# Nine expert tiles run during the routing of the last row tiles, in a graph layer with a routed mixture of experts

## The chip, the core and the metric

The kernel runs on one NeuronCore of one Trainium2 chip: TensorE (PE) multiplies, VectorE (DVE) and ScalarE (ACT) do elementwise work, GpSimd (POOL) and SyncE (SP) mostly issue transfers. The metric is the time of one execution on the device, in microseconds; lower is better.

## The reference

2048 nodes with 128 features pass a graph layer and then a routed feed-forward layer with 16 experts of hidden size 256, each row going to its two best experts:

```python
adj = adj + eye; dinv = adj.sum(1) ** -0.5              # adj is 2048 x 2048, f32
x = x + (dinv[:, None] * adj * dinv[None, :]) @ (layernorm(x) @ W.T + b)
r = layernorm(x)
top_probs, top_idx = top_k(softmax(r @ gate_w + gate_b), 2)   # then divided by their sum
hidden = silu(r @ w1[e]) * (r @ w2[e])                  # for every expert e
x = x + sum_e(dispatch[:, e] * (hidden @ w3[e]))
```

## The kernel before

**First stage.** `adj` comes in 16 row tiles of 1 MB (`load_rows`, four buffers `a_rows`). POOL adds the unit diagonal (`add_diag`, L448), TensorE turns each tile into two 1024-wide halves (L575), ScalarE copies them to `adjT` (L822), and the rows are summed by VectorE (L922), for tiles 0, 1, 5 and 10 by ScalarE (`ACT_SUMS`). POOL takes the root of the degrees (`take_root`, L453), VectorE scales the rows of the support (L940, `scaled`). A load waits for the transposes and the sum of the tile four before it. TensorE accumulates the first four row tiles on the way (`eager`, L583).

**Gather and routing.** The other 12 row tiles are gathered from `adjT` (`gather`, L614), 16 products for each. Row tiles are routed in nine groups, seven of two tiles and the last two (7 and 8) of one. For each group VectorE mixes the result into `x_mid` and takes its moments (`mix`, L982 to L995), POOL takes the root (`group_root`, L481), VectorE writes each normalised row twice into `rows` (`fill_rows`, L1006), TensorE turns it and makes the logits (`turn_rows` L635, `logits` L649), VectorE chooses two experts and their weights (`choose`, L1019 to L1049; ScalarE has the exponential between), TensorE counts the ranks (`ranks`, L662 to L668), VectorE makes the slots (`place`, L1055 and L1060), and POOL sends the rows to their slots in `x_sorted` in HBM, one indirect transfer for each row tile and choice, 32 in all (`send_rows`, L490). The order of these pieces on each engine is written out by hand. In the gaps the expert weights are split in a high part (ScalarE, L870) and a low part, the difference (L338), which is taken for 10 experts by VectorE and for 6 by POOL.

**Table.** Each expert has a region of rows in `x_sorted`. When all groups have been chosen, TensorE counts the members of each expert (L738) and VectorE works out in a chain (L1114 to L1135) which rows and which weights each of the 47 expert tiles takes. SP and TensorE read this `table` into registers (L321). SP waits for the sends of the last four groups (L387) and then loads the tiles (L392), into 12 buffers `xg`.

**Experts.** TensorE's loop goes over `s`: it transposes tile `s` (L779), multiplies tile `s-1` with both weight parts (L793 to L795), transposes the hidden rows of tile `s-3` (L761) and makes the output of tile `s-4` (L772). ScalarE copies the turned tile (L880), takes silu (L884) and copies the turned hidden rows (L888). VectorE takes the remainder of the turned tile (L1141), multiplies the hidden rows (L1146) and weighs the output (L1155). POOL sends each output tile to `y_tokens` (L522), from four buffers `y_out`. In the end SP reads `y_tokens` back in five parts (L402), VectorE adds them to `x_mid`, SP stores.

All engines run their instructions in order; a wait holds whatever is written behind it on that engine.

Of the kernel before, what the change touches and what calls it, by code (L numbers as in the profile page):

```python
# [44 lines left out]
P = 128  # L45
# [4 lines left out]
def graph_moe(nc, x, adj, w_gnn, b_gnn, gate_w, gate_b, w1, w2, w3, out):  # L50
# [5 lines left out]
    XRING = 12  # L56
    BATCH = 4
# [7 lines left out]
    ACT_SUMS = (0, 1, 5, 10)  # L65
# [10 lines left out]
    NG = len(GROUP)  # L76

# [7 lines left out]
    with ExitStack() as ctx:  # L85
# [33 lines left out]
        tile_row = sb("tile_row", [NTP, 1])  # L119
        dest = sb("dest", [P, NT, TOPK], I32)  # L120
# [15 lines left out]
        var = sb("var", [P, 2])  # L136
# [3 lines left out]
        gap = sb("gap", [P, 2])  # L140
        e_gap = sb("e_gap", [P, 2])
# [22 lines left out]
        table = sb("table", [1, 2 * NTP], I32)  # L164
# [43 lines left out]
        y_out = over([RING, D], "p (u n) -> p u n", u=RING)  # L208
# [40 lines left out]
        dest_ready = sem("dest_ready")  # L249
# [5 lines left out]
        pick_step = sem("pick_step")  # L255
        member_ready = sem("member_ready")
# [9 lines left out]
        tab_psum = sem("tab_psum")  # L266
        table_ready = sem("table_ready")
        w_loaded = [sem(f"w_loaded{i}") for i in range(len(W_STAGE))]
        high_ready = sem("high_ready")
        low_dve = sem("low_dve")  # L270
        low_pool = sem("low_pool")
# [11 lines left out]
        y_sent = [sem(f"y_sent{i}") for i in range(RING)]  # L283
# [5 lines left out]
        NCONST = 15  # L289
# [19 lines left out]
        class Entries:  # L309
# [7 lines left out]
            def load(self, batch):  # L317
                first = batch * BATCH
                n = min(BATCH, NTILE - first)
                regs = self.regs[batch % len(self.regs)][:n]  # L320
                self.eng.load(regs, table[0:1, self.column + first:self.column + first + n])  # L321
                for i, reg in enumerate(regs):
                    self.values[first + i] = self.eng.snap(reg, min_val=0, max_val=self.most)

# [9 lines left out]
        def take_low(eng, tensor_tensor, e, done):  # L334
            eng.wait_ge(high_ready, e + 1)
            low = slice(e * WROW + LOW, e * WROW + LOW + BANK)
            high = slice(e * WROW + HIGH, e * WROW + HIGH + BANK)
            tensor_tensor(w_parts[:, low], w_raw[:, low], w_parts[:, high].bitcast(F32), ALU.subtract).then_inc(done, 1)  # L338
# [4 lines left out]
        def _(sp):  # L343
# [38 lines left out]
            sp.wait_ge(table_ready, 1)  # L382
            first_row_of = Entries(sp, 0, 2, NULL_ROW)
            first_row_of.load(0)
            sp.wait_ge(pads_sent, 16 * (E + 1))
            for g in range(NG - RING, NG):
                sp.wait_ge(rows_sent[g % RING], sent(g))  # L387
            for t in range(NTILE):
                if t >= XRING:

                    sp.wait_ge(y_sent[(t - XRING) % RING], 16 * ((t - XRING) // RING + 1))
                sp.dma_start(xg[:, t % XRING, :],  # L392
                             x_sorted[bass.ds(first_row_of.values[t], P), :]).then_inc(xg_loaded[t % XRING], 16)
                if t % BATCH == 0 and t + BATCH < NTILE:
# [3 lines left out]
            for u in range(RING):  # L398
                sp.wait_ge(y_sent[u], 16 * len(range(u, NTILE, RING)))
# [10 lines left out]
        def _(pool):  # L410
# [19 lines left out]
            nc.gpsimd.iota(tile_row[:], pattern=[[0, 1]], base=0, channel_multiplier=P, **exact).then_inc(consts, 1)  # L430
            nc.gpsimd.iota(dest[:], pattern=[[TOPK * P, NT], [1, TOPK]], base=0, channel_multiplier=TOPK).then_inc(consts, 1)
# [26 lines left out]
            for g in range(1, NXG):  # L458
                x_root(g)
            for k in range(1, 5):  # L460
                add_diag(k)
            for c in range(NPAIR):
                take_root(c)
                for k in range(2 * c + 5, min(2 * c + 7, NT)):
                    add_diag(k)

# [719 lines left out]
```

## Time and profile before

| | us |
|---|---|
| median of 3 runs | 228.4 |
| lowest and highest | 227.16, 230.99 |
| the profiled execution | 229.83 |
| its span | 228.1 |

| engine | busy us | share of the span |
|---|---|---|
| PE | 191.4 | 84% |
| PEld | 166.3 | 73% |
| DVE | 146.2 | 64% |
| POOL | 115.6 | 51% |
| ACT | 100.8 | 44% |

The span runs from the first to the last instruction of one profiled execution. PEld is the weight load of TensorE, which overlaps with its matmuls. A wait is put down to what ended it. The granted clock is TensorE's, as a share of 2.4 GHz; 0.5 is its lower level of 1.2 GHz. Idle time counts only where the chain of work passes through it.

### The profile page before, as it was taken

The page shows a single profiled execution, that of the slowest core. Times are in us where ns is not written, and L with a number is a line of the kernel's source. Part 1 is how long each engine was busy: PE and PEld are TensorE (multiplying, and loading weights), DVE is VectorE, ACT ScalarE, POOL GpSimd, SP SyncE. Part 2 cuts the span into 40 slices and gives each one's busy share as a digit, 9 for nine tenths or more (in the row PEclk, how much of TensorE's full clock was granted, in tenths as well). Part 3 has the DMA queues.
Part 4 walks back from the last instruction along what each step waited for, and adds up shares of the span by engine and source line. Part 5 has one row for each costly group of instructions (what it writes and reads, how often), then busy time and mean ns, then how long its engine had stood idle before and what let it go on. Part 6 is the DMA issues. An engine that isn't in the chain of part 4 may idle for free.

```text
span 228.1 us, 4282 instructions
## 1 busy us (share of the span) xinstructions
PE 191.4 (84%) x1349; PEld 166.3 (73%) x1349; DVE 146.2 (64%) x503; ACT 100.8 (44%) x235; POOL 115.6 (51%) x149
## 2 busy tenths in 40 slices
PE   6699989999899999989796437999999999999100
PEld 6499867777589999979785335888888888887000
DVE  2677964949917785787977832566666666665045
ACT  2199786886310173241011202666666666665000
POOL 4451122221131477767687791266666666666400
PEclk9999999999999999999998575899999999999955
DMA  6998888798929954731011103123323223210098
GB/s 233 368 399 295 300 305 325 267 402 270 160 26 303 317 167 152 239 118 38 12 48 38 47 23 95 47 72 91 82 85 101 77 71 87 70 47 0 2 303 249
DMA packets 29178, 36.11 MB, mean 158 GB/s; under 512 B 3400, under 2 KB 26066, under 8 KB 27108
## 3 DMA queue, kind: packets, MB, share of 16 engines
q1 hardware_dynamic: 26336, 31.53, 43.9%
q0 software_dynamic: 2528, 4.24, 5.6%
q8 instruction: 11, 0.18, 0.3%
q10 hardware_dynamic: 292, 0.07, 0.2%
q14 instruction: 11, 0.09, 0.1%
HBM read 29.42 MB, written 7.39 MB: 161 GB/s over the span
## 4 chain that ended last, share of the span: by engine, by line
PE 61%; DMA 14%; DVE 13%; POOL 5%; issue 3%; SPq 1%; ACT 0%; POOLq 0%; DVEq 0%
PE two_banks L614 12%; PE bank L772 9%; DVE row_sum L922 6%; DMA a_rows<-in_adj 5%; PE two_banks L793 5%; PE two_banks L795 5%; PE two_banks L794 5%; PE two_banks L575 5%; PE bank L761 5%; POOL x_sorted L490 3%; PE bank L614 3%; DMA adjT<-y_tokens 3%; DMA x_mid<-in_x 3%; PE two_banks L779 2%; PE bank L583 2%
## 5 line engine op out<-in xcount | busy, mean ns | idle before, releaser
L522 POOL DMA_INDIRECT y_tokens<-a_rows x47 | 45.6, 971 | 31.2 <-issue 22.2
L490 POOL DMA_INDIRECT x_sorted<-a_rows,slot x32 | 34.8, 1088 | 14.4 <-issue 7.6
L614 PE MATMUL two_banks<-scaled,adjT 128*128 128x128 f32 x320 | 40.3, 279 | 0.0
L614 PEld LDWEIGHTS two_banks<-scaled,adjT 128*128 128x128 f32 x320 | 37.4, 192 | 0.0
L1146 DVE TENSOR_TENSOR a_rows<-a_rows,two_banks 128x256 f32<-128x256 f32 x47 | 19.8, 421 | 26.6 <-ACT a_rows L884 26.6
L822 ACT COPY adjT<-two_banks 128x1024 f32<-128x1024 f32 x32 | 31.0, 1019 | 9.5 <-PE two_banks L575 9.5
L575 PEld LDWEIGHTS two_banks<-ident,a_rows 128*128 128x128 f32 x256 | 29.9, 146 | 7.0 <-issue 4.1
L575 PE MATMUL two_banks<-ident,a_rows 128*128 128x128 f32 x256 | 32.5, 283 | 2.1 <-ACT adjT L822 1.9
L772 PE MATMUL bank<-w_raw,a_rows 128*128 x188 | 28.8, 276 | 0.1
L884 ACT ACTIVATE a_rows<-two_banks 128x256 f32<-128x256 f32 x47 | 18.0, 383 | 22.6 <-PE two_banks L795 22.6
L922 DVE TENSOR_REDUCE row_sum<-a_rows 128x1 f32<-128x2048 f32 x12 | 27.4, 2280 | 0.0
L772 PEld LDWEIGHTS bank<-w_raw,a_rows 128*128 128x128 f32 x188 | 24.7, 191 | 0.3 <-issue 0.3
L448 POOL TENSOR_TENSOR a_rows<-a_rows,ident 128x128 f32<-128x128 f32 x16 | 7.3, 456 | 32.9 <-DMA a_rows<-in_adj 32.9
L793 PE MATMUL two_banks<-w_parts,xgT 128*128 x47 | 23.4, 498 | 0.0
L880 ACT CAST xgT<-two_banks 128x128 fp32r<-128x128 f32 x47 | 12.5, 266 | 17.1 <-PE two_banks L779 11.7
L795 PE MATMUL two_banks<-w_parts,xgT 128*128 x47 | 19.2, 409 | 0.0
L794 PE MATMUL two_banks<-w_parts,xgT 128*128 x47 | 19.1, 406 | 0.0
L761 PE MATMUL bank<-ident,a_rows 128*128 128x128 f32 x94 | 18.2, 276 | 0.3 <-DVE a_rows L1146 0.3
L761 PEld LDWEIGHTS bank<-ident,a_rows 128*128 128x128 f32 x94 | 13.3, 143 | 6.9 <-DVE a_rows L1146 0.6
L1141 DVE TENSOR_TENSOR xgT<-two_banks,xgT 128x128 fp32r<-128x128 f32 x47 | 13.7, 291 | 6.4 <-ACT xgT L880 6.4
L888 ACT COPY a_rows<-bank 128x256 f32<-128x256 f32 x47 | 17.3, 367 | 0.8 <-PE bank L761 0.7
L779 PE MATMUL two_banks<-ident,a_rows 128*128 128x128 f32 x47 | 13.5, 288 | 4.9 <-DMA a_rows<-x_sorted 4.9
(131 smaller groups left out, 294.2 us busy)
## 6 DMA issues: line engine op xcount, KB each, us to landing
a_rows<-in_adj SPq DMA_DIRECT2D x16, 1024.0 KB, 7.1
a_rows<-x_sorted SPq DMA_DIRECT2D x47, 65.0 KB, 1.8
w_raw<-in_L_ffn_w SPq DMA_DIRECT2D x6, 384.0 KB, 6.6
w_raw<-in_L_ffn_w SPq DMA_DIRECT2D x2, 768.0 KB, 6.1
adjT<-y_tokens SPq DMA_DIRECT2D x3, 512.0 KB, 5.2
x_sorted<-pad SPq DMA_DIRECT2D x17, 65.0 KB, 5.8
x_mid<-in_x SPq DMA_DIRECT2D x4, 256.0 KB, 6.0
w_raw<-in_L_ffn_w SPq DMA_DIRECT2D x2, 512.0 KB, 4.7
```

The costliest lines, as they stand in the source:

```text
L490: nc.gpsimd.indirect_dma_start(x_sorted, bass.IndirectOffsetOnAxis(ap=slot[:, u, k, t:t + 1], axis=0), rows[:, u, t, k, :], None).then_inc ...
L522: nc.gpsimd.indirect_dma_start(y_tokens, bass.IndirectOffsetOnAxis(ap=xg[:, t % XRING, D + 1:ROW].bitcast(U32), axis=0), y_out[:, u, :], N ...
L575: mm = nc.tensor.transpose(two_banks[n % 2][:, j * P:(j + 1) * P], a_rows[:, u, at:at + P], ident[:])
L614: mm = nc.tensor.matmul(acc_bank(g)[:, t * D:(t + 1) * D], blocks[:, first + t, j, :], scaled[:, j, :], start=j == 0, stop=j == NT - 1)
L761: mm = nc.tensor.transpose(bank[4 + t % 2][:, c * P:(c + 1) * P], hid[:, t % 2, c * P:(c + 1) * P], ident[:])
L772: mm = nc.tensor.matmul(bank[6 + t % 2][:, 0:D], hidT[:, t % 2, c * P:(c + 1) * P], w_raw[:, bass.ds(weights_of.values[t] + (W3 + c * D), D)],
L793: nc.tensor.matmul(bank[2 + t % 2][:], xgT[:, 0, t % 2, :], high, start=True, stop=False)
L794: nc.tensor.matmul(bank[2 + t % 2][:], xgT[:, 0, t % 2, :], low, start=False, stop=False)
L795: nc.tensor.matmul(bank[2 + t % 2][:], xgT[:, 1, t % 2, :], high, start=False, stop=True).then_inc(h_psum, 1)
L822: nc.scalar.copy(adjT[:, k * N + h * HALF:k * N + (h + 1) * HALF], two_banks[n % 2][:]).then_inc(copied, 1)
L922: nc.vector.tensor_reduce(row_sum[:, k:k + 1], a_rows[:, k % RING, :], AX_X, ALU.add).then_inc(summed_dve, 1)
L1146: nc.vector.tensor_tensor(hid[:, t % 2, :], sil[:, t % 2, :], bank[2 + t % 2][:, HID:BANK], ALU.mult).then_inc(hid_ready, 1)
```

## The change

The tiles are listed twice. After the sixth group (12 row tiles) has been chosen, the first nine expert tiles (`EARLY = 9`) are listed from the members so far: only full tiles of 128 rows, counted with a shift of the counts without rounding up. SP loads them when the 24 sends of these six groups have landed, and TensorE, ScalarE and VectorE work on them between the pieces of the routing of the last four row tiles. The second list has the other 38 tiles, made from all counts less the tiles taken (`minus_taken`). Its tiles can overlap rows of early tiles, so SP overwrites the last two words of the early tiles' rows in `x_sorted` with weight 0 and a slot that is not written (`taken_marked`), nine small transfers, before any late load. The number of tiles stays 47.

```diff
+            sp.wait_ge(early_ready, 1)
+            for batch in range(EARLY // BATCH):
+                first_row_of.load(batch)
             sp.wait_ge(pads_sent, 16 * (E + 1))
-            for g in range(NG - RING, NG):
+            for g in range(EARLY_GROUPS - RING, EARLY_GROUPS):
                 sp.wait_ge(rows_sent[g % RING], sent(g))
-            for t in range(NTILE):
+            for t in range(EARLY):
+                load_tile(t)
+            for t in range(EARLY):
+                sp.wait_ge(xg_loaded[t], 16)
+                sp.dma_start(x_sorted[bass.ds(first_row_of.values[t], P), D:ROW],
+                             pad[:, D:ROW]).then_inc(taken_marked, 16)
+            sp.wait_ge(table_ready, 1)
+            first_row_of.load(EARLY // BATCH)
+            sp.wait_ge(taken_marked, 16 * EARLY)
+            for g in range(EARLY_GROUPS, NG):
+                sp.wait_ge(rows_sent[g % RING], sent(g))
+            for t in range(EARLY, NTILE):
+                load_tile(t)
```

Further: `XRING` goes from 12 to 16, the output buffers from 4 to 8 (`YRING`), a register load from 4 to 3 tiles (`BATCH`). POOL takes no low parts of weights any more; VectorE takes all 16, in runs of up to three:

```diff
-        POOL_LOW = (0, 1, 2, E - 3, E - 2, E - 1)
-        DVE_LOW = [e for e in range(E) if e not in POOL_LOW]
+            best_two(2)
+            low_parts(1)
+            low_parts(1)
+            low_parts(1)
+            choose(2)
```

VectorE fills each row once and ScalarE copies the twin; the choosing is cut in three (`best_two`, `choose`, `gates`), with the weights behind the membership; for groups 7 and 8 POOL takes the power of e in place of ScalarE's exponential. The logits move to bank 3, the early tiles' outputs all go to bank 7, and in an expert step the output of tile `s-4` is written ahead of the transposes of tile `s-3`:

```diff
+            def expert_step(s):
+                if 0 <= s - 4 < NTILE:
+                    t = s - 4
+                    pe.wait_ge(hidT_ready, t + 1)
+                    busy = t if y_bank(t) is y_bank(t - 1) else t - 1
+                    if busy > 0:
+                        pe.wait_ge(y_ready, busy)
```

In the first stage `ACT_SUMS` goes from `(0, 1, 5, 10)` to `(0, 5, 9, 13)`, and the pieces are written out one by one on PE, ACT, DVE and POOL: TensorE turns tile 0 before the first support transposes, and `eager` has one product behind each tile instead of two behind every second.

TensorE before, at the end of the routing, from the ranks of group 8 to the first products of an expert tile (L532 are dummy products that keep the engine busy, L321 the register load):

```order
L666 MATMUL bank<-member,before 128x16
L738 MATMUL bank<-members,ones 48x16
L742 MATMUL bank<-ident,table_col 1x48 x2
L532 MATMUL bank<-ident 128x128 x8
L321 TENSOR_LOAD table
L323 ISA
L779 MATMUL two_banks<-ident,a_rows 128x128
L321 TENSOR_LOAD table
L323 ISA
L779 MATMUL two_banks<-ident,a_rows 128x128
```

TensorE in the changed kernel, from the logits of group 7 on (L816 is the transpose of an expert tile, L830 to L832 its products, L769 and L770 open the ranks of group 7):

```order
L756 MATMUL two_banks<-gate_sb,a_rows 128x16
L816 MATMUL two_banks<-ident,a_rows 128x128 x2
L337 TENSOR_LOAD table
L339 ISA
L830 ISA
L830 MATMUL two_banks<-w_parts,xgT 128x512
L831 ISA
L831 MATMUL two_banks<-w_parts,xgT 128x512
L832 MATMUL two_banks<-w_parts,xgT 128x512
L769 MATMUL bank<-region_bf,ones 128x16
L770 MATMUL bank<-members,ones 128x16
```

Two transposes and the products of tile 0 now stand ahead of the ranks of group 7; the ranks of group 8 stand behind the products of tile 3, and the dummy products are gone.

VectorE before, at the end of the table's chain, with its copy (L1135), five low parts and the first work on expert tiles:

```order
L1128 SCALAR_TENSOR_TENSOR picked_row,start_sum<-is_own,first_row 48x16
L1131 TENSOR_SCALAR start_row<-start_sum,tile_row 48x1
L1132 TENSOR_SCALAR table_col<-start_row,live 48x1
L1135 CAST table<-bank 1x96
L338 TENSOR_TENSOR w_parts<-w_raw,w_parts 128x512 x5
L1141 TENSOR_TENSOR xgT<-two_banks,xgT 128x128 x2
L1146 TENSOR_TENSOR a_rows<-a_rows,two_banks 128x256
```

VectorE in the changed kernel, from the placing of group 8 (L1274, L1279) into the chain of the late table (L1339 to L1345; L1375 is the weighed output, L1366 the hidden rows, L1361 the remainder of a turned tile):

```order
L1274 TENSOR_TENSOR picked<-chosen,bank 128x2x16
L1279 TENSOR_REDUCE slot<-picked 128x2
L1375 TENSOR_SCALAR a_rows<-bank,a_rows 128x128
L1366 TENSOR_TENSOR a_rows<-a_rows,bank 128x256
L1339 TENSOR_SCALAR cnt_up<-two_banks 48x16
L1340 TENSOR_TENSOR end_row<-two_banks,region_col 48x16
L1341 TENSOR_SCALAR tiles_i<-cnt_up 48x16
L1344 TENSOR_TENSOR tiles_f<-tiles_i,minus_taken 48x16
L1345 SCALAR_TENSOR_TENSOR upto<-tiles_f,zeros_e 48x16
L1301 TENSOR_TENSOR prior<-upto,tiles_f 48x16
L1302 TENSOR_SCALAR passed,n_passed<-upto,late_no 48x16
L1375 TENSOR_SCALAR a_rows<-bank,a_rows 128x128
```

Between the early table's copy and the late one's stand the choosing of groups 6, 7 and 8, seven remainders, six hidden products and three weighed outputs.

## Rows read from the trace of the kernel before

**Rows 1.** The page's first line.

```profile
span 228.1 us, 4282 instructions
```

**Rows 2.** Windows (from:to, length): busy us of PE, PEld, DVE, ACT, POOL; clock; DMA; GB/s.

```profile
60.50:121.50 61.00, 58.22 (x491) 53.12 (x491) 44.09 (x207) 14.12 (x42) 37.26 (x42) 1.00 0.49 138
121.50:138.78 17.28, 7.38 (x37) 5.74 (x38) 9.72 (x52) 2.51 (x7) 14.04 (x11) 0.66 0.14 43
138.78:144.87 6.09, 6.09 (x22) 4.87 (x23) 1.68 (x6) 2.20 (x8) 0.00 (x0) 0.55 0.42 99
144.87:206.62 61.75, 61.75 (x422) 54.34 (x421) 39.83 (x127) 38.34 (x127) 39.88 (x42) 1.00 0.26 73
```

**Rows 3.** The chain that ended last (start, us, what), 129 to 140 us.

```profile
129.97 5.23 DMA x_sorted<-a_rows,slot
...
135.47 0.35 SPq L392
...
135.86 0.31 SPq L321
...
136.83 1.90 DMA a_rows<-x_sorted
...
139.68 0.43 PE two_banks L793
```

**Rows 4.** Timeline of PE (start, us): the transposes of tiles 4, 9 and 46.

```profile
144.87 0.27 PE L779 MATMUL two_banks<-ident,a_rows 128*128 128x128 f32 x1
...
152.21 0.27 PE L779 MATMUL two_banks<-ident,a_rows 128*128 128x128 f32 x1
...
206.62 0.27 PE L779 MATMUL two_banks<-ident,a_rows 128*128 128x128 f32 x1
```

**Rows 5.** Timeline of POOL: two low parts, send 24 and the last send.

```profile
108.87 2.49 POOL L338 TENSOR_TENSOR w_parts<-w_raw,w_parts 128x512 fp32r<-128x512 f32 x2
...
118.02 0.95 POOL L490 DMA_INDIRECT x_sorted<-a_rows,slot  x1 [0.30 <-issue]
...
129.97 3.88 POOL L490 DMA_INDIRECT x_sorted<-a_rows,slot  x1 [0.31 <-issue]
```

**Rows 6.** Timeline of DVE beside them.

```profile
108.42 3.02 DVE L1027 TENSOR_TENSOR chosen<-iota_e,best_at 128x64 f32<-128x64 f32 x1
...
129.94 3.08 DVE L338 TENSOR_TENSOR w_parts<-w_raw,w_parts 128x512 fp32r<-128x512 f32 x5
```

**Rows 7.** The chain at the end of the first stage.

```profile
59.93 0.43 DVE scaled L940
...
60.50 1.95 PE bank L583 x4
```

**Rows 8.** Groups of instructions by line: busy us, mean ns; idle before them.

```profile
L522 POOL DMA_INDIRECT y_tokens<-a_rows x47 | 45.6, 971 | 31.2 <-issue 22.2 <-DVE a_rows L1155 9.0
L614 PE MATMUL two_banks<-scaled,adjT 128*128 128x128 f32 x320 | 40.3, 279 | 0.0
...
L1146 DVE TENSOR_TENSOR a_rows<-a_rows,two_banks 128x256 f32<-128x256 f32 x47 | 19.8, 421 | 26.6 <-ACT a_rows L884 26.6
...
L1155 DVE TENSOR_SCALAR a_rows<-bank,a_rows 128x128 f32<-128x128 f32 x47 | 16.2, 345 | 1.2 <-PE bank L772 1.2
...
L1141 DVE TENSOR_TENSOR xgT<-two_banks,xgT 128x128 fp32r<-128x128 f32 x47 | 13.7, 291 | 6.4 <-ACT xgT L880 6.4
...
L338 DVE TENSOR_TENSOR w_parts<-w_raw,w_parts 128x512 fp32r<-128x512 f32 x10 | 6.5, 678 | 0.0
```

**Rows 9.** Windows of DVE alone: choosing group 6; mix 8 with group 7; the table's chain.

```profile
117.50:120.14 2.64, 2.03 (x17) 1.00 0.15 50
121.10:124.27 3.17, 2.96 (x18) 0.92 0.13 42
126.83:129.20 2.37, 2.09 (x17) 0.50 0.17 56
```

**Rows 10.** The page's DMA issues: out, in, engine, count, KB each, us to landing.

```profile
x_sorted<-pad SPq DMA_DIRECT2D x17, 65.0 KB, 5.8
```

More of the change, by code:

```diff
@@ L76, in graph_moe @@
     NG = len(GROUP)
+    routed = sum(n for _, n in GROUP[:EARLY_GROUPS]) * P * TOPK
+    assert routed - E * (P - 1) > (EARLY - 1) * P and EARLY % BATCH == 0
     cuts = [0, NT // 4, NT // 2, 3 * NT // 4, 7 * NT // 8, NT]
@@ L799, in _ @@
+            count(NG % 2, late_count)
+            expert_step(5)
+            expert_step(6)
+            turn_table(table_rows(bank[6]), 18)
+            for s in range(7, NTILE + 4):
+                expert_step(s)
         @block.scalar
@@ new lines, in _ @@
+            low_parts(1)
+            mix(4)
+            best_two(3)
+            low_parts(1)
+            fill_rows(4)
+            low_parts(1)
+            choose(3)
+            gates(3)
+            place(3)
+            low_parts(1)
+            low_parts(1)
+            best_two(4)
+            low_parts(1)
+            choose(4)
+            mix(5)
+            place(4)
+            low_parts(1)
+            gates(4)
+            fill_rows(5)
+            low_parts(1)
+            low_parts(1)
@@ new lines, in _ @@
+            best_two(5)
+            choose(5)
+            gates(5)
+            place(5)
+            mix(6)
+            early_a()
+            early_b()
+            fill_rows(6)
+            mix(7)
+            early_entries()
+            fill_rows(7)
+            best_two(6)
+            choose(6)
+            mix(8)
+            place(6)
+            best_two(7)
+            gates(6)
+            fill_rows(8)
+            tile_rest(0)
+            choose(7)
+            tile_rest(1)
+            gates(7)
@@ new lines, in _ @@
+            place(7)
+            hidden(0)
+            tile_rest(2)
+            hidden(1)
+            best_two(8)
+            tile_rest(3)
+            choose(8)
+            hidden(2)
+            gates(8)
+            tile_rest(4)
+            place(8)
+            gated(0)
+            hidden(3)
+            late_a()
+            late_b()
+            gated(1)
+            tile_rest(5)
+            late_c()
+            hidden(4)
+            late_d()
+            gated(2)
+            tile_rest(6)
@@ L1159, in _ @@
+            hidden(5)
+            late_entries()
+            for t in range(3, NTILE):
+                gated(t)
+                if t + 4 < NTILE:
+                    tile_rest(t + 4)
+                if t + 3 < NTILE:
+                    hidden(t + 3)
             for q, part in enumerate(PART):
```

777 lines of the change are left out of this document (483 added, 294 removed).

## The prediction

> **What bounds the kernel now.** I read the windows by stage first, then the chain that ended last, then the timelines of the engines around the gap that these show. The windows [rows 2] say that TensorE is the bound twice: 58.2 of 61.0 us busy while the mixed rows are gathered and routed (60.5 to 121.5), and 61.7 of 61.7 us in the steady expert loop (144.87 to 206.62). Between them, from 121.5 to 138.8, it is busy 7.4 of 17.3 us, and 8 dummy products are part of that; then 6.1 us run at a granted clock of 0.55, that is mostly the lower level of 1.2 GHz [rows 2]. So in a span of 228.1 us [rows 1] there is one hole of some 13 us. The chain [rows 3] says what ends the hole: the last indirect send of rows to `x_sorted` on POOL, whose data has landed 5.23 us after 129.97, then SP's load (0.35 us to issue, 1.90 us to land), then the first transpose of an expert tile at 138.78. Nothing of the expert stage can start before every one of the 32 sends has landed, because the table and the loads wait for all of them.
>
> The loop's pace is in the timeline of the tile transposes [rows 4]: tile 4 at 144.87, tile 9 at 152.21, tile 46 at 206.62, so (206.62 - 144.87) / 42 = 1.470 us per tile. From the transpose of tile 46 to the end of the span 228.10 - 206.62 = 21.5 us pass, and the change leaves that part as it is. So all that counts is **when tile 9 is transposed**: behind it come 37 more tiles at 1.47 us and the same tail.
>
> **The change, part by part.**
>
> *Early tiles.* Nine of the 47 tiles are listed from the members of the first six groups and are loaded when those groups' 24 sends have landed. The number of tiles stays 47, so no work is saved; nine tiles move into the hole. To count the saving I work out the new time of tile 9.
>
> *The way to tile 0.* Send 24 started at 118.02 before [rows 5]. POOL's subtractions of weights went (three of its six stood between sends; two of them are the 2.49 us row) [rows 5], and with them the wait of VectorE's `chosen`, which took 3.02 us once instead of 0.2 while those ran [rows 6]. Against that the first send starts some 0.4 us later, since the turning of group 0 is put two products later on TensorE. A weight row runs as three-in-a-row or two-in-a-row on VectorE now and can hold a send (below). I take send 24 at 115.6, landed 2.2 us later (the last send's 5.23 less the 3 us by which it was held [rows 3, 6]), SP's 0.35 and the 1.90 us of landing [rows 3], with some 0.3 between: tile 0 can be transposed near 120.4. TensorE comes there at about the same time: its gathers are 192 products, each two matmuls of 0.279 us that overlap [rows 8]; they ended before the mix of group 8 at 121.10 [rows 9], and without the wait for `chosen` (2.8 us of it in [rows 6]) and with 0.8 us of shift they end near 119.
>
> *The late table.* This I expect to be last. Its copy stands on VectorE behind everything that the order puts between the early table (group 8's gather is then still running; about 116.6) and it. From the rows: the choosing of the two-tile group 6, with place, 2.6 us; mix of group 8 with choosing, filling and placing of one single tile, 3.2 us, and the same without the mix (about a third of it) for the other, 2.1 us [rows 9]; 7 remainders at 0.29, 6 hidden products at 0.42 and 3 gated outputs at 0.345 [rows 8], 2.0 + 2.5 + 1.0 = 5.6 us; the table's chain 2.4 us [rows 9]; and some 1.1 us because the gates are now three steps one behind another, not laid between others (3 groups, near 0.35 each). Sum 17.0 us, without any wait: 133.6. Waits are to be added: VectorE stands at the remainder of tile 0 until TensorE and ScalarE have turned it (from about 119.5 to 122), then at the placing of group 8, since `ranks(8)` is behind the products of tiles 0 to 3 on TensorE, and these start after a stretch of little work, so at the lower clock, at which one tile's three products took 3 x 0.43 us [rows 3]. I allow 2.5 + 1.6 = 4.1 us: late table at 137.7. Queued behind it are SP's late loads and TensorE's own register load for tile 9. SP needs 0.31 us for the registers, 0.35 us for the issue and 1.90 us to land, and with the gaps between some 3.1 us (from 135.47 to 138.73 it was 3.26 with two issues) [rows 3]: **tile 9 at 140.8**, where it was 152.21 [rows 4]: 11.4 us less.
>
> *The sends as the other end.* After send 24 come three roots or powers and eight sends; at 0.95 us and 0.3 between two [rows 5] from the weights of group 6 (near 122) they take 10.2 us, with one power between of some 0.7, so the last starts near 132 and has landed near 134.2. That is before 137.7, so it is covered by 3.5 us; alone it would give tile 9 at 136.7.
>
> *Nine marking transfers.* They stand on SP behind the early loads, nine issues of 0.35 us as the loads have [rows 3], between 122 and 126, and SP then waits for the table until 137.7 anyway. The trace has no transfer of 8 bytes a row; below it is bounded by nothing, above by the 5.8 us of a pad store [rows 10]. Covered by more than 5 us, or 10 by the send's 2.2.
>
> *Orders of the first stage.* The sum of row 1 moves to VectorE and that of row 13 to ScalarE. Before, the end of this stage is VectorE's: sum, `scaled` at 59.93, product at 60.50 [rows 7]. VectorE keeps 12 sums; it gets one more ahead of row 4 and one less behind row 12. The chain through the loads (a load waits for the sum four rows earlier, which waits for a root that POOL does behind a later row's landing) is untouched. I get -1 to +2 us and take 0.
>
> *Rings, twin rows, powers.* ScalarE copies the second row of each pair instead of VectorE filling it; ScalarE was busy 14.1 of 61.0 us there, so that lies beside other work [rows 2]. VectorE has six more weight subtractions at 0.68, 4.1 us [rows 8], all before the early tiles; two fills a group and the 2.8 us wait of `chosen` go, and it had 61.0 - 44.1 = 16.9 us idle [rows 2]. Cost 0; with that cover gone it would be at most the 4.1 us.
>
> *The steady loop.* Same instructions; TensorE still has 1.47 us of work per tile [rows 4], VectorE 0.291 + 0.421 + 0.345 = 1.06 us [rows 8]. POOL sends 47 outputs at 0.971 + 0.30 us [rows 5, 8], from 133 on, so until 193; the last output is due near 199. It stays hidden.
>
> **A rule weighed.** Five subtractions ran on VectorE from 129.94 for 3.08 us, and the send that began at 129.97 took 3.88 us instead of 0.95 [rows 5, 6]. The Trainium skill, page "SBUF — State Buffer", section "Who interferes with whom", says that a VectorE instruction with two SBUF inputs shuts out a GpSimd instruction that reads SBUF until it is done. By that rule, and the trace agrees, four runs of two or three subtractions would each hold a send, up to 0.9 to 1.6 us, some 3 us in all; by the other rows, all near 0.95 us, it would be nothing. Most falls into POOL's own waits for slots, and what is left is inside the 115.6 above.
>
> **Sum.** Profiled span 228.1 - 11.4 + 0 = 216.7 us. The profiled execution took 229.8 with its surroundings and the median of the three runs is 228.4, so its span stands almost at the median: I forecast 228.4 - 11.4 = **217.0 us**.
>
> **The rivals.**
>
> - *Late table without waits (faster still).* VectorE's waits are small and the sends end the hole: tile 9 at 136.7, 15.5 us less, 212.9 us. For it: VectorE has only 17 us of work there. Against: it stands behind ScalarE and TensorE in that stretch. Chance 0.13.
> - *The early tiles run at the lower clock.* TensorE idles near 119 to 122, and before it fell to 0.5 in such a stretch and was raised again only 5 us into unbroken work [rows 2]. At that level a tile costs up to 2 x 1.47 = 2.9 us; eight from 122.5 end at 145.7, tile 9 there: 6.5 us less, 221.9 us. With it goes the case that tile 0 is late by 3 us, since the last groups' choosing stands behind its remainder on VectorE. Against: each step has full work, so the clock should rise on the way. Chance 0.22.
> - *It does nothing.* The late table slips until tile 9 is again near 150, because y(t) of the early tiles share one PSUM bank and wait for VectorE each time. Price: five more rounds of 2 us each. 226 us. Chance 0.07.
> - *Slower.* The marking transfers: 128 pieces of 8 bytes each in HBM, and every late load waits for all nine. They start near 122; the point from which they decide is 137.7, and from which the kernel is slower is 137.7 + 11.4 = 149. That is 27 us for nine, 3 us each one after another. A send of 128 rows lands in 2.2 us and they overlap. Then 230 us or more. Chance 0.03.
>
> **How the numbers follow.** Forecast 0.55, with its own range 214.5 to 219.5; the rivals 0.13, 0.22, 0.07, 0.03. The range from 212 to 223 takes in the first three and an error of -1 to +2 in the first stage, and leaves out about 0.15. About 2% (4.6 us) is what a measurement of this kernel can tell from no change. Faster by more than that, below 223.8: 0.90. Within: 0.07. Slower: 0.03.
>
> **What would show it.** Right: the first expert transposes near 120 between the turning of groups 7 and 8; the copy of the late table on VectorE near 137 to 138, and behind it SP's load, then tile 9 near 141; the last send before 134; 1.47 us a tile afterwards; the first product of the gather at 60 to 62. Wrong: tile 9 released by a send or by marking; a granted clock of 0.5 through 120 to 140; sends spaced wider than 1.3 us outside the runs of subtractions; a pace above 1.5 us a tile, or SP's late loads waiting for `y_sent`. A first stage that ends outside 59.5 to 62.5 would shift everything.

## The result, and the profile after

| | before | changed |
|---|---|---|
| median of 6 runs, us | 228.4 | 221.1 |
| lowest and highest | 226.97, 230.99 | 219.97, 227.71 |

The ratio is 0.968, with a 95% interval from 0.964 to 0.972: 7.3 us less, where 11.4 were forecast. Two of the six runs of the changed kernel (226.54 and 227.71 us) fell in a slower state of the chip and are left out of the ratio. The profile below is of the changed kernel run once more, unedited (`e0_after` in the next section): 221.07 us with a span of 219.3, against 229.8 and 228.1 before.

The windows by stage, with the columns of [rows 2]: the gather and routing, the stretch up to the first expert product, the low clock, the rest up to tile 9, and the tile loop from tile 9 to tile 46.

```profile
span 219.3 us, 4364 instructions
59.00:119.20 60.20, 58.45 (x498) 53.17 (x496) 46.24 (x223) 18.70 (x52) 33.35 (x40) 1.00 0.54 142
119.20:122.00 2.80, 0.95 (x3) 0.64 (x4) 2.02 (x13) 0.73 (x3) 1.86 (x3) 0.83 0.56 125
122.00:128.00 6.00, 6.00 (x23) 4.17 (x23) 2.33 (x12) 1.79 (x6) 2.64 (x4) 0.51 0.32 56
128.00:138.68 10.68, 9.58 (x65) 7.33 (x64) 8.34 (x41) 5.01 (x16) 8.20 (x9) 1.00 0.18 56
138.68:197.59 58.91, 57.81 (x372) 46.72 (x371) 36.34 (x112) 34.23 (x111) 36.49 (x38) 1.00 0.29 76
```

The hole of 17.3 us is gone. From 119.2 to 138.68 TensorE is busy 16.5 of 19.5 us. The last window is new in another way: in [rows 2] the loop was busy all of its 61.75 us, here 57.81 of 58.91.

The timeline of TensorE, tiles 0, 9 and 46 (answers to [rows 4]):

```profile
119.29 0.30 PE L816 MATMUL two_banks<-ident,a_rows 128*128 128x128 f32 x1 [0.77 <-DMA a_rows<-x_sorted]
...
138.68 0.27 PE L816 MATMUL two_banks<-ident,a_rows 128*128 128x128 f32 x1
...
197.59 0.27 PE L816 MATMUL two_banks<-ident,a_rows 128*128 128x128 f32 x1
```

Tile 9 comes 152.21 - 138.68 = 13.5 us sooner. From there to tile 46 it takes 58.91 us, or 1.592 us a tile; before it was 206.62 - 152.21 = 54.41, or 1.471. That gives back 4.5 us. Behind tile 46 stand 219.3 - 197.6 = 21.7 us (21.5 before). The sum, -13.5 + 4.5 + 0.2 = -8.8, is the difference of the two spans.

Where 4.5 us went is seen in the loop. Here the step from one tile to the next, twice, on TensorE of the changed kernel:

```profile
166.41 0.40 PE L832 MATMUL bank<-w_parts,xgT 128*128 x1
166.88 0.71 PE L799 MATMUL bank<-w_raw,a_rows 128*128 x4
167.42 0.38 PE L808 MATMUL bank<-ident,a_rows 128*128 128x128 f32 x2
...
168.22 0.40 PE L832 MATMUL two_banks<-w_parts,xgT 128*128 x1
168.46 0.61 PE L799 MATMUL bank<-w_raw,a_rows 128*128 x4
```

From the last product of a tile (L832) to the product with the third weight (L799) it is 0.24 us in the second case and 0.47 in the first, and the first product of the first case is itself longer (0.71 for 0.61). It happens at every third tile: those take 1.82 us instead of 1.475. What stands there in the program is the load of three table entries into registers. By line, with minimum, median and maximum in ns, the register loads of the kernel before (four entries each) and of the changed one (three):

```profile
L321 SPq TENSOR_LOAD <-table x12: 295/306/674, 130.0 to 190.8; - x12
L321 PEldq TENSOR_LOAD <-table x12: 329/332/778, 130.0 to 197.5; - x12
```

```profile
L337 SPq TENSOR_LOAD <-table x16: 469/676/865, 113.8 to 177.0; - x16
L337 PEldq TENSOR_LOAD <-table x16: 534/766/966, 120.4 to 194.5; - x16
```

A load of three costs more than twice a load of four. It was there to be read before the change: 47 tiles in loads of four leave a last load of three, and that is the maximum of both rows of before, 674 and 778 ns.

The same loads stand on the way to tile 0. The chain after, from the early table on:

```profile
113.58 0.17 DVE table L1334
...
113.76 0.86 SPq L337
...
114.79 0.72 SPq L337
...
115.67 0.67 SPq L337
...
116.62 0.41 issue
...
117.19 1.97 DMA a_rows<-x_sorted
```

And the sends, first, 24th and last, with the two tables on VectorE (answers to [rows 5]):

```profile
75.46 1.22 POOL L568 DMA_INDIRECT x_sorted<-a_rows,slot  x1 [2.91 <-DVE slot L1279]
...
113.48 0.96 POOL L568 DMA_INDIRECT x_sorted<-a_rows,slot  x1 [0.30 <-issue]
...
132.51 0.96 POOL L568 DMA_INDIRECT x_sorted<-a_rows,slot  x1 [0.30 <-DVE a_rows L1375]
```

```profile
113.58 0.16 DVE L1334 CAST table<-bank 1x18 int32<-1x18 f32 x1
...
135.18 0.22 DVE L1357 CAST table<-bank 1x76 int32<-1x76 f32 x1
```

What set the start of tile 9 is neither of these. The chain from the ranks of group 8 to tile 9 (L1375 weighs the output of tile 0, L799 is the product with the third weight, L816 the transpose of a tile):

```profile
129.63 0.12 PE bank L770
...
130.22 0.27 DVE a_rows L1375
130.49 0.24 issue
130.72 0.71 PE bank L799 x4
...
137.92 0.71 PE bank L799 x4
138.63 0.22 PE bank L808 x2
138.85 0.11 PE two_banks L816
```

From 121.65 to 129.8 the chain is TensorE's own tile work, most of it in the window at a clock of 0.51. Then VectorE makes the slots of group 8 and weighs the output of tile 0, for which TensorE stands 0.83 us, and from 130.72 TensorE is busy up to tile 9 but for 0.3 us. The late table is not on the chain. It was only just in time: SyncE issued the load of tile 9 at 136.52, and these loads land 1.9 us later.

### The profile page after: what moved, and what is told of

It is laid out like the page before. It is cut to its first block, busy times and chain, and to the rows that moved or that the text cites. A ratio compares the mean times of both kernels' runs of the same rounds, so it can differ in the third digit from the quotient of the medians.

```text
span 226.0 us, 4364 instructions
## 1 busy us (share of the span) xinstructions
PE 192.0 (85%) x1336; PEld 160.3 (71%) x1336; DVE 147.9 (65%) x510; ACT 105.2 (47%) x242; POOL 107.2 (47%) x149
## 4 chain that ended last, share of the span: by engine, by line
PE 56%; DMA 19%; DVE 7%; issue 6%; POOL 5%; SPq 3%; ACT 1%; ACTq 1%; POOLq 0%; DVEq 0%
PE two_banks L721 12%; DMA a_rows<-in_adj 10%; PE bank L799 8%; PE two_banks L659 6%; DMA gate_b_row<-in_L_ffn_gate_b 3%; DVE row_sum L1122 3%; PE bank L721 3%; DMA adjT<-y_tokens 3%; DMA a_rows<-x_sorted 2%; PE bank L667 2%; POOL y_tokens L580 2%; PE two_banks L830 2%; PE two_banks L816 2%; PE two_banks L832 2%; PE bank L832 2%
## 5 line engine op out<-in xcount | busy, mean ns | idle before, releaser
L580 POOL DMA_INDIRECT y_tokens<-a_rows x47 | 46.2, 983 | 27.6 <-issue 16.4
L568 POOL DMA_INDIRECT x_sorted<-a_rows,slot x32 | 32.4, 1013 | 14.4 <-issue 9.6
L799 PEld LDWEIGHTS bank<-w_raw,a_rows 128*128 128x128 f32 x188 | 25.2, 193 | 15.5 <-issue 15.2
L799 PE MATMUL bank<-w_raw,a_rows 128*128 x188 | 31.1, 288 | 3.7 <-ACT a_rows L1024 1.1
L1361 DVE TENSOR_TENSOR xgT<-two_banks,xgT 128x128 fp32r<-128x128 f32 x47 | 13.7, 291 | 11.6 <-ACT xgT L1016 8.0
L1375 DVE TENSOR_SCALAR a_rows<-bank,a_rows 128x128 f32<-128x128 f32 x47 | 16.3, 347 | 2.6 <-PE bank L799 2.4
L1024 ACT COPY a_rows<-bank 128x256 f32<-128x256 f32 x28 | 10.4, 373 | 14.6 <-PE bank L808 14.6
L667 PE MATMUL bank<-adjT,scaled 128*128 128x512 f32 x32 | 16.3, 606 | 0.0
L1366 DVE TENSOR_TENSOR a_rows<-a_rows,two_banks 128x256 f32<-128x256 f32 x24 | 10.1, 421 | 8.3 <-ACT a_rows L1020 8.3
L1366 DVE TENSOR_TENSOR a_rows<-a_rows,bank 128x256 f32<-128x256 f32 x23 | 9.7, 421 | 8.6 <-ACT a_rows L1020 8.6
L816 PE MATMUL two_banks<-ident,a_rows 128*128 128x128 f32 x47 | 13.4, 284 | 1.4 <-DMA a_rows<-x_sorted 1.4
L1020 ACT ACTIVATE a_rows<-two_banks 128x256 f32<-128x256 f32 x24 | 9.2, 384 | 9.1 <-PE two_banks L832 9.1
L830 PE MATMUL two_banks<-w_parts,xgT 128*128 x24 | 11.8, 492 | 1.3 <-DVE xgT L1361 1.3
L558 POOL TENSOR_TENSOR rstd<-var,minus_half 128x2 f32<-128x2 f32 (+1 forms) x9 | 6.6, 728 | 12.8 <-DVE var L1208 12.8
```

The costliest lines, as they stand in the source:

```text
L568: nc.gpsimd.indirect_dma_start(x_sorted, bass.IndirectOffsetOnAxis(ap=slot[:, u, k, t:t + 1], axis=0), rows[:, u, t, k, :], None).then_inc ...
L580: nc.gpsimd.indirect_dma_start(y_tokens, bass.IndirectOffsetOnAxis(ap=xg[:, t % XRING, D + 1:ROW].bitcast(U32), axis=0), y_out[:, t % YRIN ...
L667: mm = nc.tensor.matmul(bank[4][:], scaled[:, j, :], v[:, :, j * P:(j + 1) * P], start=j == 0, stop=j == NT - 1)
L799: mm = nc.tensor.matmul(y_bank(t)[:, 0:D], hidT[:, t % 2, c * P:(c + 1) * P], w_raw[:, bass.ds(weights_of.values[t] + (W3 + c * D), D)], s ...
L816: nc.tensor.transpose(xgT_bank(s)[:, 0:P], xg[:, s % XRING, 0:D], ident[:]).then_inc(xgT_psum, 1)
L830: nc.tensor.matmul(h_bank(t)[:], xgT[:, 0, t % 2, :], high, start=True, stop=False)
```

## The experiments

Each ratio is to the kernel before on the same chip, with its 95% interval. Times are medians.

### Loads of three or of four, and what stands behind them

**The changed kernel again.**

> The changed kernel once more, unedited, as the base for the other runs and for a profile that a later start of the first stage does not shift. Expected 221 us (220 to 222). Both theories say of its rows: in the steady loop two tiles take 1.47 us each and each third one 1.83 us, and the register loads of three entries take 0.67 to 0.79 us on either engine.

Measured: 221.55 us, ratio 0.966 (0.960 to 0.972). Its rows are those above.

**Loads of four entries, each beginning at a multiple of four.**

```diff
-    BATCH = 3
+    BATCH = 4
+        LOADS = [(0, 4, 0), (4, 4, 4), (8, 1, 8), (8, 4, EARLY)] + [(t, min(4, NTILE - t), t) for t in range(12, NTILE, 4)]
             def load(self, batch):
-                first = batch * BATCH
-                n = min(BATCH, NTILE - first)
+                first, n, keep = LOADS[batch]
```

> The changed kernel with its table entries loaded into registers four at a time (tiles 0 to 3, 4 to 7, 8 alone; then a load of tiles 8 to 11 of which 9 to 11 are kept, then 12 to 15 and so on). Theory A, a load of three entries costs more than twice one of four (0.77 against 0.33 us on TensorE, 0.69 against 0.31 on SyncE) and shows as a stop of 0.36 us before every third tile: the stops go, a tile takes 1.47 us throughout, SyncE issues tile 0's load some 1.2 us sooner, and the time falls by 37 x 0.12 = 4.4 us or slightly more, to 215.5 to 217 us. Theory B, the stop comes from where the load stands (right ahead of the expert's last product, whose address is in a register): loads of four leave a stop of about the same size before every fourth tile, and only 0.5 to 1.5 us are gained, 219.5 to 220.5 us.

Measured: 215.58 us, ratio 0.944 (0.937 to 0.950), and 216.29 us, 0.945 (0.940 to 0.949), when it was run again as `g2_four_aligned`. That is 6.0 us less than `e0_after` and beyond its interval, so theory A is right on the time. The loads, and three rows of the loop:

```profile
L340 SPq TENSOR_LOAD <-table x13: 297/303/677, 114.5 to 169.3; - x13
L340 PEldq TENSOR_LOAD <-table x13: 316/334/775, 120.2 to 187.1; - x13
```

```profile
168.63 0.40 PE L836 MATMUL bank<-w_parts,xgT 128*128 x1
168.86 0.61 PE L803 MATMUL bank<-w_raw,a_rows 128*128 x4
169.31 0.38 PE L812 MATMUL bank<-ident,a_rows 128*128 128x128 f32 x2
```

The stop is gone except before tile 44 (the last load has three entries). Tiles 12 to 43 take 45.81 us, 1.478 each. Tile 9 is at 136.68, and the first send of that execution at 76.48, so from first send to tile 9 it is 60.2 us instead of 63.2, and behind it 55.33 instead of 58.91: 3 us less ahead of tile 9 and 3.6 us less behind it, of which the later first send takes 1.0 back in this pair of profiles.

Not all of the 3 us belongs to the loads. In the profile of the changed kernel TensorE's clock was low from about 121 to 128 us, in this one only up to 125 (0.57 on average from 121 to 125). Two of the kernels below also have aligned loads of four, and the clock was low in their profiles for as long as in the changed kernel's (0.57 from 120 to 128 us): `f2_first_stage_before` and `g4_best`. There tile 9 stands 61.7 and 61.6 us behind the first send. So of the 3 us some 1.4 go with the clock, whose low stretch differs between profiles of kernels with the same order here, and some 1.6 with the register loads.

**Hidden transposes ahead of the product, loads of three kept.**

```diff
+                def y_step():
...
+                def hidT_step():
...
+                for part in ((y_step, hidT_step) if s < EARLY + 4 else (hidT_step, y_step)):
+                    part()
```

> The changed kernel with loads of three as it has them, but from step 13 of the tile loop on the transposes of the hidden row tile stand ahead of the product with the third weight, as in the kernel before. Theory B (the place of the register load right ahead of a product with an address in a register makes the stop): the stops vanish, 216.5 to 217.5 us. Theory A (the size of the load): the stop only moves to the next instruction with such an address, or shrinks by what the two transposes (0.22 us) can cover, 219 to 221 us.

Measured: 219.69 us, ratio 0.957 (0.952 to 0.962). Its interval touches that of `e0_after`, but the pace in the trace is plain: from tile 12 at 147.00 to tile 46 at 197.20, 1.476 us a tile, although each load on TensorE still takes 0.77 us. So theory B is right on the pace. Its time was missed by 2.2 us or more: tile 9 at 141.11 is 63.6 us behind the first send (77.49), as with loads of three at that place, and the load of tile 11 landed only 3.9 us after its issue in that execution, where 1.9 is usual, with TensorE waiting for it. The time itself lies in theory A's range.

**Loads of three in the kernel before.**

```diff
-    BATCH = 4
+    BATCH = 3
```

> The kernel before with one edit: its table entries are loaded three at a time instead of four. Theory A: the loads take 0.67 to 0.79 us instead of 0.31 to 0.33, a tile of the loop takes 1.59 us on average instead of 1.47, and the time rises by some 4 to 5.5 us, to 232 to 234 us. Theory B (the order of that loop is what matters, and it is left as it was): no change within 0.7 us, 228 to 229 us.

Measured: 229.23 us, ratio 1.002 (0.999 to 1.005). Theory A is wrong here. TensorE's loads take a median of 0.778 us, and tiles 9 to 46 take 54.7 us, 1.478 each. The order of that loop, transposes first, is what the kernel before had.

So neither cause does it alone. A load of three entries (0.77 us) *and* the product with a register address directly behind it cost 0.36 us a time; either one by itself costs nothing that can be seen. What I take from the rows, without a run that shows it: TensorE's sequencer works ahead of the array (the load of `e3_before_three` begins 0.9 us ahead of the product it stands behind in the program), the load of three eats that lead, and the two transposes, which need no register, feed the array until the next addresses are made.

**Loads of four that begin at tile 9, off the multiples of four.**

```diff
-        LOADS = [(0, 4, 0), (4, 4, 4), (8, 1, 8), (8, 4, EARLY)] + [(t, min(4, NTILE - t), t) for t in range(12, NTILE, 4)]
+        LOADS = [(0, 4, 0), (4, 4, 4), (8, 1, 8)] + [(t, min(4, NTILE - t), t) for t in range(EARLY, NTILE, 4)]
```

> As the kernel with aligned loads of four entries, but the late loads begin at tile 9 (9 to 12, 13 to 16 and so on), so that none starts at a multiple of four entries. Theory A, what matters is that a load has four entries: each takes 0.31 to 0.34 us and the time is the same, 215 to 216.5 us. Theory F, what matters is that a load is aligned to 16 bytes (those of three entries are not, except every fourth): they take 0.7 to 0.9 us, the stops come back before every fourth tile, and the time is 218.5 to 220.5 us.

Measured: 221.61 us, ratio 0.967 (0.963 to 0.971).

```profile
L340 SPq TENSOR_LOAD <-table x13: 305/882/977, 115.9 to 175.7; - x13
L340 PEldq TENSOR_LOAD <-table x13: 316/1002/1127, 121.6 to 195.3; - x13
```

Theory F in its kind, and the time worse than it gave: the count of four alone buys nothing. A load of four that begins at entry 9, 13 and so on takes 0.88 us on SyncE and 1.00 on TensorE, three times the aligned one.

The stops fit. They are now some 0.6 us before every fourth tile (tile 17 at 151.65 is 2.07 us behind tile 16), where loads of three made 0.35. The last load of the changed kernel has two entries and takes 0.53 us, and the step there is 1.56 us (tile 45 at 196.12), a stop of 0.09. With the order of the changed kernel, then, some 0.4 us of a load on TensorE are covered and what goes beyond is paid; an aligned load of four stays under it.

### What the early tiles are worth

**All tile work behind the late table.** Base: `e1_four_aligned`. On the three engines the calls are moved, on TensorE like this:

```diff
             logits(7)
-            expert_step(0)
-            expert_step(1)
             ranks(7)
...
             turn_table(table_rows(bank[6]), 18)
-            for s in range(7, NTILE + 4):
+            for s in range(0, NTILE + 4):
```

> The kernel with aligned loads of four entries (215.6 us), its tile work undone where it runs early: on TensorE, ScalarE and VectorE the first seven steps of the tile loop stand behind the late table, everything else (two tables, early loads, new first stage, new routing) stays. Theory A, the early tiles in the hole are what the change gains: tile 0 is transposed near 135 us, tile 9 near 150 us instead of 136.7, and the time is 13 to 14 us longer than with them less what the late table gains by itself (its VectorE queue is shorter by 13 tile operations of 0.3 to 0.4 us, some 4 us): 224 to 227 us. Theory B, most of the gain is in the first stage and the routing written anew: 218 to 221 us.

Measured: 222.54 us, ratio 0.972 (0.969 to 0.976): between the theories, 7.0 us more than its base and 6 less than the kernel before. TensorE at tiles 0 and 1 and at tile 9, and VectorE:

```profile
130.71 0.69 PE L820 MATMUL two_banks<-ident,a_rows 128*128 128x128 f32 x2
...
145.51 0.27 PE L820 MATMUL two_banks<-ident,a_rows 128*128 128x128 f32 x1
```

```profile
130.89 0.22 DVE L1354 CAST table<-bank 1x76 int32<-1x76 f32 x1 [0.64 <-PE bank L789]
```

The x tiles lie ready. TensorE stands 3.97 us for the last column of the table, turns it, and transposes tile 0 at once, before the table has even been copied; it waits for no load. The late table is also 4.1 us sooner, counted from the first send (52.7 us for 56.9), since no tile work stands ahead of it on VectorE.

**The early loads undone as well.**

```diff
             sp.wait_ge(early_ready, 1)
+            sp.wait_ge(table_ready, 1)
```

> As the kernel with aligned loads of four entries and all tile work behind the late table (222.5 us), and SyncE also waits for the late table before it reads the first entries, so that the nine early loads are undone too. Theory G, most of what that kernel gains over the kernel before (6 us) comes from x tiles that lie ready when the late table is there: tile 0 is transposed 2.5 to 3.5 us after the table instead of at once, and the time rises by 2.5 to 4 us, 225 to 226.5 us. Theory H, the late table is itself that much sooner (130.9 us in that run against 137.4 for tile 0 before): the loads are worth under 1.5 us, 222.5 to 224 us.

Measured: 227.8 us, ratio 0.996 (0.993 to 0.999). That is 5.3 us more, beyond theory G's bound; theory H is out.

```profile
128.21 0.23 DVE L1355 CAST table<-bank 1x76 int32<-1x76 f32 x1 [0.64 <-PE bank L790]
```

```profile
133.00 0.45 PE L821 MATMUL two_banks<-ident,a_rows 128*128 128x128 f32 x1 [4.89 <-DMA a_rows<-x_sorted]
```

TensorE stands 4.89 us for the first load. Some 1.2 us of it are SyncE's three register loads (0.50, 0.31 and 0.41 us), the rest is the issue and the landing of the x rows. With this the gain is taken apart, in the order in which the parts were undone. In ratios: 0.996 with nothing early, 0.972 with the loads early, 0.945 with the tiles run early too, and 0.966 to 0.968 with the loads of three. In microseconds that is some -1, -5.5, -6 and then +5 back.

### The first stage, the clock, and a last try

**First stage ordered as before.** Base: `e1_four_aligned`. The lists of calls of TensorE, ScalarE, VectorE and GpSimd up to the last row sum are those of the kernel before, and:

```diff
-    ACT_SUMS = (0, 5, 9, 13)
+    ACT_SUMS = (0, 1, 5, 10)
```

> The kernel with aligned loads of four entries, with the orders of the first stage (row sums on ScalarE and VectorE, transposes and early products on TensorE, diagonals on GpSimd) as the kernel before has them. Prediction on record: the first stage is worth nothing within 1 us, so 215 to 216.5 us and a first send at the same time. Theory C: the first send came 1.6 us sooner in the changed kernel's undisturbed profile than before (75.46 against 77.09) because of these orders, so 217 to 218 us.

Measured: 217.25 us, ratio 0.950 (0.946 to 0.954). This left it open, so it was run again beside its partner:

> The same with the first stage's orders of the kernel before, once more against its partner, since the first comparison (217.25 against 215.58 us, on two sets of runs) left it open. Worth nothing within 1 us: 215 to 216.6 us. Worth 1.6 us or more (theory C): 217 to 218 us.

> The kernel with aligned loads of four entries once more, as the partner of the next two runs on the same chip: 215 to 216 us.

Measured: 216.82 us, ratio 0.945 (0.940 to 0.951), and the partner 216.29, 0.945 (0.940 to 0.949). The orders are worth nothing that can be measured. The second pair differs by 0.2 us; its interval alone would still admit theory C's 1.6. Against that theory stands the first send, which varies between executions by more than the orders move it: in nine profiles with the new orders it lies between 75.42 and 78.16 us, with the old ones at 76.53, 77.09, 77.44 and 78.33. And in the first pair it is the same in both profiles (76.53 and 76.48), while tile 9 comes 61.7 us behind it instead of 60.2: those 1.5 us arise after the first stage, with the longer stretch at the low clock.

**Dummy products where TensorE waits.**

```diff
             turn_rows(7)
+            keep_busy(3)
             logits(7)
+            keep_busy(3)
             expert_step(0)
+            keep_busy(1)
             expert_step(1)
...
                     if t == 0:
+                        keep_busy(5)
```

> The kernel with aligned loads of four entries plus twelve 128 by 128 dummy products on TensorE where it waits between the last products of the first table's cover and the first expert product (around 117 to 121 us); their output is read by nobody. In the run without them the granted clock fell to 0.53 of full speed from about 121.5 to 125 us, after TensorE had stood idle for most of 3 us. Theory D, that half clock sets when the late table is ready and when tile 9 starts: the clock stays at full speed, tiles 1 to 3 come 1 to 2 us sooner and so do tile 9 and the end, 213.5 to 214.8 us. Theory E, VectorE's queue sets it: the clock stays up and the time does not move, 215 to 216 us.

Measured: 214.94 us, ratio 0.941 (0.936 to 0.945), which is not apart from the base's 0.944. Windows of the base, then of this kernel (columns of [rows 2]):

```profile
122.00:125.00 3.00, 3.00 (x16) 1.84 (x15) 1.10 (x6) 1.25 (x4) 1.92 (x2) 0.53 0.48 91
125.00:136.68 11.68, 10.60 (x71) 8.22 (x71) 9.20 (x47) 5.54 (x18) 8.40 (x9) 1.00 0.23 57
```

```profile
122.00:125.00 3.00, 3.00 (x22) 2.06 (x21) 1.32 (x8) 1.18 (x4) 1.91 (x2) 1.00 0.64 132
125.00:136.68 11.68, 10.61 (x72) 8.23 (x72) 9.23 (x47) 5.56 (x19) 8.41 (x9) 1.00 0.23 57
```

The clock stays up, and the late table (133.34 in both) and tile 9 (136.67 for 136.68) do not move: theory E on the time. What the dummies cost up to tile 2 they gave back behind it. The chains of both profiles show why: from about 126 to 128.7 us they run over VectorE, through the choosing of group 8 to the weighing of tile 0's output (at 128.46 in the base and 128.42 here), for which TensorE waits, and from there over TensorE to tile 9. So VectorE's queue holds TensorE, not the late table. This holds for a low clock that ended at 125. Where it lasted up to 128 us, as in the changed kernel, tile 9 came some 1.4 us later; dummy products were not tried on such an execution.

**A last load of four and an earlier scaling.** The copy of the table takes in one entry more for it.

```diff
-            place(8)
             gated(0)
+            place(8)
...
-        LOADS = [(0, 4, 0), (4, 4, 4), (8, 1, 8), (8, 4, EARLY)] + [(t, min(4, NTILE - t), t) for t in range(12, NTILE, 4)]
+        LOADS = [(0, 4, 0), (4, 4, 4), (8, 1, 8), (8, 4, EARLY)] + [(t, 4, t) for t in range(12, NTILE, 4)]
```

> The kernel with aligned loads of four entries with two more edits: the last load takes four entries as well (three took 0.78 us on TensorE and made a stop of 0.34 us before tile 44), and on VectorE the scaling of tile 0's output stands ahead of the slots of the last group, so that TensorE's product of tile 1 into the same bank waits less (0.96 us before it in the profile). Expected 1.1 to 1.3 us less than the partner, 213.8 to 214.8 us, if TensorE's waits set the end there; nothing from the second edit, 215 to 215.6 us, if VectorE's queue does.

Measured: 215.4 us, ratio 0.940 (0.936 to 0.944), against the partner's 0.945. The intervals overlap, so a gain is possible but not shown, and the time lies where it was expected if the second edit does nothing. The stop before tile 44 is gone (tiles 43, 44 and 45 at 188.30, 189.77 and 191.25). TensorE still waits twice for VectorE's scaling, 0.23 and 0.64 us, where it waited 0.96 once; the wait moved one tile on. It is the lowest median ratio of all runs, and it and the warm kernel, both with aligned loads of four, are 2.5 to 3% under the changed kernel.

## Why the prediction was right or wrong

**Side and range.** The time is 4.1 us above the forecast, inside the range, and outside the forecast case's own range of 214.5 to 219.5. The hole was filled as described. One term of the sum was wrong, and it was taken for certain; and the path that was to set tile 9 was not the one that did.

**Tile 9, right in time, wrong in its path.** Forecast 11.4 us sooner. Measured 13.5, of which 75.46 for 77.09 at the first send is 1.6 us that by all that the runs show belongs to the execution and not to the change (experiment on the first stage). That leaves 11.9. But the late table was to be last, and it is not on the chain: TensorE's work on the tiles, part of it at the low clock, and VectorE's weighing of tile 0's output are. TensorE's own work from tile 0 to tile 9 was never added up in the prediction. That both paths end within some tenths of each other is luck.

**The way to tile 0, right for the wrong reasons.** Forecast 120.4, measured 119.29. Send 24 was put at 115.6 and started at 113.48; the early table was put at 116.6 and came at 113.58. Both were too late by 0.5 to 1.4 us beyond the shift of the first send. What was too short was SyncE: 0.31 us was taken for the registers, from the row of a load of four. There are three loads of three, 0.86 + 0.72 + 0.67 = 2.25 us, and from the table to the first issue it takes 3.4 us. In `e1_four_aligned` this falls to 2.6 us.

**The late table, right in sum.** From the early to the late table 17.0 us of work and 4.1 us of waits were forecast, 21.1 in all; measured 135.18 - 113.58 = 21.6, with VectorE standing for 6.0 us of it in the waits that the trace names. So there was some 1.5 us less of work and 1.9 us more of waiting. The 3.5 us from the late table to tile 9, for the forecast 3.1, are no proof of the path behind it, since TensorE was what tile 9 waited for.

**Sends, marking transfers, first stage: right.** The last send starts at 132.51 (near 132 forecast) and is covered. SyncE's list of waits has none for marking. The first stage was taken at 0, and the experiment shows nothing else.

**The steady loop, wrong: the step that failed.** "Same instructions; TensorE still has 1.47 us of work per tile." They are not the same: `BATCH` went from 4 to 3, and the product with the third weight now stands ahead of the transposes and right behind the register load. Both edits were in the diff and neither was priced. The loop took 1.592 us a tile, 4.5 us in 37 tiles, and this term alone is more than the whole miss of 4.1. A pace above 1.5 us a tile was named as a sign of error, without a cause. The sign beside it, late loads that wait for `y_sent`, did no harm: SyncE waited there 17 times, 16.4 us in all, and TensorE stood for the load of no tile after tile 1.

**The rule weighed, mostly wrong here.** By it the runs of subtractions were to hold the sends for some 3 us in all. VectorE after, two of the runs, and the sends on GpSimd beside them:

```profile
80.94 1.88 DVE L374 TENSOR_TENSOR w_parts<-w_raw,w_parts 128x512 fp32r<-128x512 f32 x3
...
102.67 1.29 DVE L374 TENSOR_TENSOR w_parts<-w_raw,w_parts 128x512 fp32r<-128x512 f32 x2
```

```profile
82.08 0.96 POOL L568 DMA_INDIRECT x_sorted<-a_rows,slot  x1 [0.30 <-issue]
...
103.02 1.85 POOL L568 DMA_INDIRECT x_sorted<-a_rows,slot  x1 [1.43 <-issue]
```

The send at 82.08 starts inside the run of three and takes what all take. Only the one at 103.02 is held, by 0.9 us and 1.1 us of the idle time before it, some 2 us; it is held alike, for 1.85 us, in every profile with the changed routing. The runs at 79.00 and 94.98 hold none. What sets the held ones apart (this one, and the last send before the change) was not tried.

**The rivals.** The lower clock did appear, 6 us at 0.51, and TensorE's work in it is on the chain. Its price was far from the 5 us by which that rival put tile 9 later: a low stretch of this length goes with some 1.4 us at tile 9, and one that ends at 125 with nothing that can be measured. The 221.9 us of that rival is close to the measured time by luck. The sends never ended the hole; that tile 9 came at 136.67 with the clock up and short register loads, the place which the rival with the sends gave it, is luck as well. "Does nothing" and "slower" had no part.

**What the hole was.** The prediction priced the early tiles as one thing, by the time of tile 9. The runs split it: of the some 12 us that are gained before the loads of three take 5 back, 5.3 are there because x tiles are loaded before the late table is ready, and could be had without running one tile early.

## What to carry to other kernels

When a diff changes a batch size, read the small control instructions of the batch in the trace, on every engine that issues them, and above all the odd one at the end: here it had the new size already. In a loop in which one engine is busy all the time, what its control instructions cost depends on what stands behind them (here nothing with two transposes behind, 0.35 us with a product), so its instructions have to be compared in order, and not only counted. When two queues could each set a time, add up both: here the one that was not added up set it. When work is moved ahead of a barrier, try its loads alone first; here they were nearly half of the gain.

## What the runs showed of the hardware

The cost of loading table entries from SBUF into registers (`TENSOR_LOAD`) goes by alignment as much as by count. Medians on SyncE and TensorE: four entries from a multiple of four 0.30 and 0.33 us, three entries 0.68 and 0.77, four entries off that multiple 0.88 and 1.00. The changed kernel's last load has two entries and took 0.47 and 0.53 us, the shortest of its rows. Entry 8 loaded alone, in `f4_four_unaligned`, took 0.32 us on either engine. So three entries cost more than four, whether they begin at a multiple of four or not: in `e1_four_aligned` the last load begins at entry 44 and took 0.68 and 0.78. So an aligned four costs what one entry costs, and otherwise each entry more adds about 0.2 us. The first load on an engine took 0.50 to 0.52 us even as an aligned four. The Trainium skill, page "Runtime: NRT & Kernel Launch", section "Instruction fetch mechanics", gives some 200 ns a register for the runtime's own loads from HBM; these rows agree in size for SBUF, and the aligned four are its exception.
